# Joining two heads' exponentials and the small query blocks' maxima in a transformer layer on eight cores

### What is the reference?

```python
q, k, v = project(layernorm(x))            # q and k with RoPE
scores = einsum('bkgqd,bkvd->bkgqv', q, k) / sqrt(16)
probs = softmax(where(causal, scores, min))
x = x + layernorm(einsum('bkgqv,bkvd->bkgqd', probs, v) @ Wo.T)
h = layernorm(x) / 128
inter = trunc(clip(silu(h @ Wg.T) * (h @ Wu.T) * 128, -128, 127))
out = x + layernorm(trunc(clip((inter @ Wd.T) * 128, -128, 127)))
```

### What was edited?

The six exponentials of a pair become three, each over two PSUM banks (one for each head). The maximum banks go from three to two, and the score banks from three single ones to two pairs. Blocks 3 and 2 keep one maximum unit for each head; block 1 has one product and one reduction for both heads, and so has block 0. A pair has six maximum units as before, and an "SM" step now has two score units and two maximum units. The transposes "T" stand after the second of three steps instead of the fourth of six, and "O" 1 ahead of both "W" 0 products instead of between them. The position of some weight splits moves with the steps.

```diff
--- before.py
+++ after.py
@@ -66,12 +66,11 @@
 K_BANK, Q_BANK, V_BANK = (4, 5), (6, 7), 0
 KT_BANK = ((1, 2), (3, 4))
 QT_BANK = (5, 6, 7, 5)
-MAX_BANK = (1, 2, 3)
-S_BANK, PV_BANK, T_BANK = (4, 5, 6), 0, 7
-NU = 3
-PU = 2 * NU
+MAX_BANK = (1, 2)
+S_BANK, PV_BANK, T_BANK = ((3, 4), (5, 6)), 0, 7
+PU = 6
 PARTS = ((0,), (1,), (2, 3))
-SU = 2 * len(PARTS)
+SU = len(PARTS)
 PROB0 = [sum(S - P * i for i in range(kb)) for kb in range(TB + 1)]
 WO_BANK, O_BANK, OT_BANK, X2_BANK, DN_BANK = (3, 4), (1, 2), (5, 6), (6, 7), (6, 1)
 GU_BANK, QT2_BANK, WARM_BANK = ((2, 3), (4, 5)), (7, 0), 7
@@ -79,26 +78,26 @@
 
 WARM_LOAD, WARM_WO, WARM_NORM = (17, 4, 0, 0), 2, 10
 
-T_AFTER = 3
-
-
-LEAD = 5
-ATTENTION = [("M", 0), ("M", 1), ("M", 2), ("P", 2), ("M", 3), ("Q", 2), ("M", 4), ("P", 3), ("M", 5), ("Q", 3), ("M", 6), ("M", 7),
-             ("T", 0)] + [("M", PU + u) for u in range(2, LEAD)]
+T_AFTER = 1
+
+
+LEAD = 4
+ATTENTION = [("M", 0), ("M", 1), ("P", 2), ("M", 2), ("Q", 2), ("M", 3), ("P", 3), ("M", 4), ("Q", 3), ("M", 5), ("M", 6), ("M", 7),
+             ("T", 0), ("M", 8), ("M", 9)]
 for j in range(NPAIR - 1):
     for i in range(SU):
-        u = (j + 1) * PU + LEAD + i
+        u = (j + 1) * PU + LEAD + 2 * i
         ATTENTION += [("SM", j, i, u) if u < NPAIR * PU else ("S", j, i)]
-        ATTENTION += [("V", 0, i)] * (j == 2 and i < TB) + [("T", j + 1)] * (i == T_AFTER)
-ATTENTION += [("S", 3, i) for i in range(3)] + [("O", 0), ("S", 3, 3), ("V", 1, 0), ("S", 3, 4), ("S", 3, 5)]
-ATTENTION += [("V", 1, 1), ("V", 1, 2), ("OT", 0), ("V", 1, 3), ("W", 0, 0), ("O", 1), ("W", 0, 1)]
+        ATTENTION += [("V", 0, kb) for kb in ((0,), (1, 2), (3,))[i] if j == 2] + [("T", j + 1)] * (i == T_AFTER)
+ATTENTION += [("S", 3, 0), ("O", 0), ("S", 3, 1), ("V", 1, 0), ("S", 3, 2), ("V", 1, 1)]
+ATTENTION += [("V", 1, 2), ("OT", 0), ("V", 1, 3), ("O", 1), ("W", 0, 0), ("W", 0, 1)]
 
 
 GU_EARLY, GU_LATE = [[f"gu{c}{k}" for c in cs for k in range(KD)] for cs in ((0, 1), (2, 3))]
 LATE_ALONG = 2
 WD_SPLIT = [f"wd{i}" for i in range(len(WD_CUT) - 1)]
 
-BETWEEN = {(0, 1): "gu03", (0, 3): "gu10", (1, 1): "gu11", (1, 3): "gu12", (2, 1): "gu13", (3, 0): "gu20", (3, 1): "gu21"}
+BETWEEN = {(0, 0): "gu03", (0, 1): "gu10", (1, 0): "gu11", (1, 1): "gu12", (2, 0): "gu13", (3, 0): "gu20", (3, 1): "gu21"}
 SCALAR = [("T", 0)]
 for j in range(NPAIR):
     for i in range(SU):
@@ -276,6 +275,10 @@
 
             return w_loaded[name[:3] if name[:2] == "gu" else name[:2]]
 
+        def max_unit(i):
+
+            return ((i % 2,), TB - 1 - i // 2) if i < 4 else ((0, 1), 5 - i)
+
         def max_bank(u):
             return MAX_BANK[u % len(MAX_BANK)]
 
@@ -439,10 +442,10 @@
                     act.activation(qT[rows, j, :], ps[rows, T_BANK, :], ACT.Copy).then_inc(mt_copied, 1)
                 elif step[0] == "E":
                     _, j, i = step
-                    n, (half, pair), (part, e) = j * SU + i, divmod(j, 2), divmod(i, 2)
-                    o, end = PROB0[PARTS[part][0]], PROB0[PARTS[part][-1] + 1]
+                    n, (half, pair), banks = j * SU + i, divmod(j, 2), S_BANK[(j * SU + i) % len(S_BANK)]
+                    o, end = PROB0[PARTS[i][0]], PROB0[PARTS[i][-1] + 1]
                     act.wait_ge(score_psum, n + 1)
-                    act.activation(probs[half][:, 2 * pair + e, o:end], ps[:, S_BANK[n % len(S_BANK)], 0:end - o],
+                    act.activation(probs[half][:, 2 * pair:2 * pair + 2, o:end], ps[:, banks[0]:banks[1] + 1, 0:end - o],
                                    ACT.Exp, scale=float(SCALE)).then_inc(exp_done, 1)
                 elif step[0] == "O":
                     half = step[1]
@@ -593,17 +596,10 @@
 
             for j in range(NPAIR):
                 for u in range(j * PU, (j + 1) * PU):
-                    e, kind = divmod(u - j * PU, NU)
-                    src, m = bank(max_bank(u)), mx[j]
+                    heads, qb = max_unit(u - j * PU)
                     dve.wait_ge(max_psum, u + 1)
-                    if kind < 2:
-                        qb = TB - 1 - kind
-                        dve.tensor_reduce(m[:, qb, e:e + 1], src[:, 0:(qb + 1) * P], AX.X, ALU.max,
-                                          negate=True).then_inc(max_read, 1)
-                    else:
-                        dve.tensor_reduce(m[:, 1, e:e + 1], src[:, 0:2 * P], AX.X, ALU.max, negate=True)
-                        dve.tensor_reduce(m[:, 0, e:e + 1], src[:, 2 * P:3 * P], AX.X, ALU.max,
-                                          negate=True).then_inc(max_read, 1)
+                    dve.tensor_reduce(mx[j][:, qb, heads[0]:heads[-1] + 1], bank(max_bank(u))[:, 0:(qb + 1) * P * len(heads)].rearrange(
+                        "p (e n) -> p e n", e=len(heads)), AX.X, ALU.max, negate=True).then_inc(max_read, 1)
 
                 dve.wait_ge(max_read, (j + 1) * PU)
                 if j >= 2:
@@ -819,33 +815,31 @@
 
             def max_waits(u):
 
-                g, kind, k = u // NU, u % NU, max_bank(u)
-                if kind == 0:
-                    pe.wait_ge(qt_copied, g // 2 + 1)
+                j, i = divmod(u, PU)
+                if i == 0:
+                    pe.wait_ge(qt_copied, j + 1)
                 if u == 0:
                     pe.wait_ge(kt_act, 4)
                     pe.wait_ge(kt_dve, 4)
                     pe.wait_ge(masks_ready, 4)
-
-                before = [v for v in range(u) if max_bank(v) == k]
-                if before:
-                    pe.wait_ge(max_read, before[-1] + 1)
+                if u >= len(MAX_BANK):
+                    pe.wait_ge(max_read, u - len(MAX_BANK) + 1)
 
             def max_products(u):
 
-                g, kind, k = u // NU, u % NU, max_bank(u)
-                j, e = g // 2, g % 2
-                for i, qb in enumerate((TB - 1 - kind,) if kind < 2 else (1, 0)):
-                    n, o = max(qb + 1, 2) * P, i * 2 * P
-                    pe.matmul(ps[:, k, o:o + n], qT[:, j, qb * P:(qb + 1) * P], kT[:, j, e, 0:n],
-                              start=(i == 0), stop=False, skip_group_check=True)
+                j, i = divmod(u, PU)
+                heads, qb = max_unit(i)
+                n = qb + 1
+                pe.matmul(blocks(max_bank(u), n * len(heads)).rearrange("p (e k) q -> p e k q", k=n),
+                          qT[:, j, qb * P:(qb + 1) * P],
+                          kT[:, j, heads[0]:heads[-1] + 1, 0:n * P].rearrange("p e (k q) -> p e k q", q=P),
+                          start=True, stop=False, skip_group_check=True)
 
             def max_mask(u):
 
-                kind, k = u % NU, max_bank(u)
-                n, o = (1, (TB - 1 - kind) * P) if kind < 2 else (2, P)
-                pe.matmul(ps[:, k, o:o + n * P].rearrange("p (b q) -> p b q", b=n), identb[:, 0, :], maskb[:, 0:n, :],
-                          start=False, stop=True, skip_group_check=True).then_inc(max_psum, 1)
+                heads, qb = max_unit(u % PU)
+                pe.matmul(blocks(max_bank(u), TB)[:, qb:(qb + 1) * len(heads):qb + 1, :], identb[:, 0, :],
+                          maskb[:, 0:len(heads), :], start=False, stop=True, skip_group_check=True).then_inc(max_psum, 1)
 
             def score_waits(j, i):
 
@@ -860,24 +854,26 @@
 
             def score_products(j, i):
 
-                k, (part, e) = S_BANK[(j * SU + i) % len(S_BANK)], divmod(i, 2)
-                for kb in PARTS[part]:
-
-                    dst, src = blocks(k, TB)[:, 0:TB - kb, :], blocks_of(qT[:, j, kb * P:S])
-                    if kb == TB - 1:
-                        dst, src = blocks(k, TB)[:, 2:4, :], src.broadcast_to([P, 2, P])
-                    pe.matmul(dst, kT[:, j, e, kb * P:(kb + 1) * P], src, start=(kb < TB - 1), stop=False,
-                              skip_group_check=True)
-
-            def score_mask(j, i):
-
-                k, n = S_BANK[(j * SU + i) % len(S_BANK)], len(PARTS[i // 2])
-                pe.matmul(blocks(k, TB)[:, 0:2 * n - 1:2, :], maskb[:, 0, :], identb[:, 0:n, :], start=False, stop=True,
-                          skip_group_check=True).then_inc(score_psum, 1)
+                for e, k in enumerate(S_BANK[(j * SU + i) % len(S_BANK)]):
+                    for kb in PARTS[i]:
+
+                        dst, src = blocks(k, TB)[:, 0:TB - kb, :], blocks_of(qT[:, j, kb * P:S])
+                        if kb == TB - 1:
+                            dst, src = blocks(k, TB)[:, 2:4, :], src.broadcast_to([P, 2, P])
+                        pe.matmul(dst, kT[:, j, e, kb * P:(kb + 1) * P], src, start=(kb < TB - 1), stop=False,
+                                  skip_group_check=True)
+
+            def score_masks(j, i):
+
+                n = len(PARTS[i])
+                for k in S_BANK[(j * SU + i) % len(S_BANK)]:
+                    ins = pe.matmul(blocks(k, TB)[:, 0:2 * n - 1:2, :], maskb[:, 0, :], identb[:, 0:n, :], start=False,
+                                    stop=True, skip_group_check=True)
```

(13 more changed lines are left out.)

### What does the profiler show before the change?

The page is one execution under the profiler, slowest core; times in us unless marked ns, Lnnn a source line. Parts: engine busy times, 40 slices in busy tenths (PEclk is TensorE's granted clock), DMA queues, the critical chain, the costliest instruction groups (busy, mean ns, idle before and its releaser), DMA issues.

```text
span 94.2 us, 1506 instructions; the slowest of 8 cores (93.1 to 94.2 us)
## 1 busy us (share of the span) xinstructions
PE 80.7 (86%) x540; PEld 63.0 (67%) x540; DVE 69.3 (74%) x173; ACT 50.1 (53%) x90; POOL 30.1 (32%) x45
## 2 busy tenths in 40 slices
PE   4992999999999997979996978997999999997300
PEld 1350899999887775753563456643999999996200
DVE  4647805699796996978999924799979999470790
ACT  5002525285896599995789665883802222262310
POOL 7950095364017739696694000000000000000000
PEclk9999759999999999999999999999999999999955
DMA  1979999999999999991000000000000000000003
GB/s 23 184 231 354 286 307 329 325 349 329 309 327 321 320 383 319 325 323 51 0 0 0 0 0 0 7 0 0 0 0 0 7 0 0 0 0 0 0 3 111
DMA packets 2599, 13.02 MB, mean 138 GB/s; under 512 B 288, under 2 KB 800, under 8 KB 1696
## 3 DMA queue, kind: packets, MB, share of 16 engines
q1 hardware_dynamic: 2448, 12.80, 43.7%
q10 hardware_dynamic: 144, 0.13, 0.4%
HBM read 12.66 MB, written 0.26 MB: 137 GB/s over the span
## 4 chain that ended last, share of the span: by engine, by line
PE 63%; ACT 13%; DVE 11%; DMA 7%; issue 2%; SPq 1%; DVEq 0%; ACTq 0%
PE ps L979 16%; PE ps L745 13%; DMA x<-x 7%; PE ps L740 6%; PE ps L992 6%; PE ps L886 5%; ACT probs L445 5%; PE ps L869 4%; PE ps L840 4%; ACT guh L382 3%; PE ps L908 2%; ACT qT L439 2%; PE ps L772 2%; DVE stats L651 2%; PE ps L896 1%
## 5 line engine op out<-in xcount | busy, mean ns | idle before, releaser
L351 POOL TENSOR_TENSOR gul<-gu_raw,guh 128x256 fp32r<-128x256 f32 x24 | 19.6, 845 | 11.7 <-ACT guh L382 11.7
L445 ACT ACTIVATE probs<-ps 128x384 f32<-128x384 f32 (+1 forms) x24 | 11.9, 529 | 3.0 <-PE ps L875 2.8
L869 PE MATMUL ps<-qT,kT 128*128 128x256 f32 (+2 forms) x32 | 10.9, 392 | 1.1 <-ACT qT L439 1.1
L788 PE MATMUL ps<-warm 128*128 128x512 bf16 x33 | 9.1, 426 | 1.3 <-POOL warm L318 1.3
L601 DVE TENSOR_REDUCE mx<-ps 128x1 f32<-128x512 f32 (+1 forms) x16 | 9.3, 618 | 0.9 <-PE ps L847 0.9
L840 PE MATMUL ps<-kT,qT 128*128 128x256 f32 (+2 forms) x32 | 9.4, 354 | 0.0
L869 PEld LDWEIGHTS ps<-qT,kT 128*128 128x128 f32 x32 | 5.4, 190 | 4.6 <-ACT qT L439 1.6
L624 DVE TENSOR_TENSOR wdl<-wd_raw,wdh 128x1536 fp32r<-128x1536 f32 (+1 forms) x4 | 7.3, 1829 | 0.1
L382 ACT ACTIVATE guh<-gu_raw 128x768 fp32r<-128x768 f32 x8 | 6.7, 842 | 0.7 <-DMA gu_raw<-gu 0.7
L788 PEld LDWEIGHTS ps<-warm 128*128 128x128 bf16 x33 | 3.5, 108 | 5.4 <-issue 1.7
L359 ACT ACTIVATE sd<-mv,epsc 128x1 f32<-128x1 f32 x7 | 2.0, 292 | 9.1 <-DVE mv L513 9.1
(11 more groups left out here) (108 smaller groups left out, 187.8 us busy)
## 6 DMA issues: line engine op xcount, KB each, us to landing
gu_raw<-gu SPq DMA_DIRECT2D x2, 1536.0 KB, 16.1
wd_raw<-wd SPq DMA_DIRECT2D x1, 2816.0 KB, 15.4
gu_raw<-gu SPq DMA_DIRECT2D x1, 1408.0 KB, 25.0
x<-x SPq DMA_DIRECT2D x4, 256.0 KB, 5.6
wq<-wq SPq DMA_DIRECT2D x1, 1024.0 KB, 9.3
wo_raw<-wo SPq DMA_DIRECT2D x1, 1024.0 KB, 20.9
gu_raw<-gu SPq DMA_DIRECT2D x1, 1024.0 KB, 27.7
wk<-wk SPq DMA_DIRECT2D x1, 256.0 KB, 6.6
```

The costliest lines, as they stand in the source:

```text
L351: ins = pool.tensor_tensor(lo[:, cols], raw[:, cols], hi[:, cols], ALU.subtract)
L445: act.activation(probs[half][:, 2 * pair + e, o:end], ps[:, S_BANK[n % len(S_BANK)], 0:end - o], ACT.Exp, scale=float(SCALE)).then_inc(exp ...
L788: pe.matmul(bank(WARM_BANK), warm[:, 0:P], warm[:, :], start=True, stop=True)
L869: pe.matmul(dst, kT[:, j, e, kb * P:(kb + 1) * P], src, start=(kb < TB - 1), stop=False, skip_group_check=True)
```

### How long did it take before?

| | |
|---|---|
| measured time (median of 3) | 95.82 us (95.81 to 95.83) |
| the profiled execution: time, span | 96.31 us, 94.2 us (cores 93.1 to 94.2) |
| busy: PE, PEld, DVE, ACT, POOL | 80.7, 63.0, 69.3, 50.1, 30.1 us |
| chain that ended last, by engine | PE 63%, ACT 13%, DVE 11%, DMA 7% |
| exponentials (L445), 24 | 11.9 us busy, mean 529 ns |
| maxima of blocks 3 and 2 (L601), 16 | 9.3 us busy, mean 618 ns |
| score products (L869), 32 | 10.9 us busy, mean 392 ns |
| maximum products (L840), 32 | 9.4 us busy, mean 354 ns |

### What was expected?

The prediction took a hand-off in turns between ScalarE and TensorE, not one engine, to bound the attention stage. Its terms, +0.15 - 0.45 - 0.4 + 0.35 = -0.35 us, gave 95.5 us, range 94.9 to 96.2 us.

### What happened to the run time?

New time over old: 1.008, so slower.

| kernel | time, median | ratio to the kernel before (95% interval) |
|---|---|---|
| before | 95.81 us (95.41 to 95.83, 5 runs) | 1 |
| changed | 96.51 us (96.23 to 96.77, 5 runs) | 1.008 (1.0051 to 1.0109) |

The change costs 0.7 us. The forecast was 95.5 us, with 94.9 to 96.2 as its range: the wrong side.

A forecast was written before the change was run, and what follows sets the result against it.

The forecast's parts named there:

- Start of a pair: Attention stage, pair's start: joined exponential waits for both heads' products and masks, starts near 38.1 us; +0.15 us, once.
- the strongest way to slower: Two maximum banks, two units per step: TensorE waits for VectorE, each pair grows 0.3 us or more; 96.5 us; slower 0.26.
- Merging exponentials saves ScalarE next to nothing: ScalarE in attention: joined first exponential 1.0 us, the two others 0.76 us, against two 384-wide ones in 0.76 us before.
- Last maxima's transposes ahead of a V block: TensorE: the last maxima's transposes now precede the fourth probability-times-V block, which took 0.43 us; -0.45 us.
- Last pair: Split weight copy no longer parts both heads' first exponentials; V product starts earlier, ScalarE runs without waits; -0.4 us.
- The order at the end: Second half's transposes precede the first output product, TensorE idles for ScalarE's copy, output products delay last o transposes; +0.35 us.

### Why was the prediction wrong?

The main cause is the third PSUM bank that the maxima gave up. With two banks and two units in a step, the second maximum product waits until VectorE has read the last unit of the step before, and the score masks, hence the exponentials, stand behind that product on TensorE. With a third bank given back and all else of the change kept, the stretch from the first maximum product to the last o transposes (those of the normalised attention output, "OT" 1) falls from 34.61 to 33.18 us (33.76 before the change), and the ratio to the kernel before goes from 1.008 (1.0051 to 1.0109) to 0.988 (0.980 to 0.996). Taking the bank from the kernel before, and nothing else, makes that kernel 1.9% slower (1.0131 to 1.0248). The hold on the score masks is one of two paths: with the masks ahead of the waiting products the exponential started 0.87 us after the score product instead of 1.59, but the stretch fell only to 34.26 us, as the maxima still came late and the transposes of pair 2's maxima waited 0.71 us for them. There the split of these maxima on VectorE took 1.27 us instead of 0.34, beside GpSimd's work; no run takes that part out.

- **Start of a pair: the step that failed.** The forecast put the joined exponential 1.24 us after the pair's first score product, from the spacing of products that waited for nothing, and charged 0.15 us, once. Measured were 1.59 us, and 0.24, 0.40 and 0.67 us lost up to pair 0, in pair 0 and in pair 1: 1.31 us. The spacing was right for products that don't wait: with the third bank the exponential starts 1.23 us after, and the three losses are 0.04, 0.05 and 0.12 us. What was left out is the wait for VectorE's reads of the step before. On the profiled core the score product starts at 36.95 us; VectorE began these two reads at 36.91 us and they take 1.02 us, so the second maximum product could not start before 37.93 us, 0.98 us after the score product. It started at 37.98; by the spacing alone its turn came at about 0.8 us after. The wait comes back in the following steps, 0.41 us in the next one and 0.15 in the one after, and so the cost comes in every pair and not once.
- **The wait was named, and priced as unlikely.** As the strongest way to slower, the forecast had TensorE waiting for VectorE ahead of the score masks, 0.3 us or more in each pair, and 96.5 us. The time was 96.51. That it came to this figure is partly chance: the tail, which this story gave nothing, did give back. A bank count can be held against the order of the steps: a product of unit u waits for the read of u-2 with two banks, and in a step with two units u-2 and u-1 were both released at the end of the step before, so VectorE's two reads lie on TensorE's path.
- **Merging exponentials saves ScalarE next to nothing: right, as far as it was run.** Two exponentials again, in place of each joined one, left the stage at 34.58 us against 34.61, and the first one started 1.53 us after the score product, hardly earlier than 1.59. That run had two maximum banks, with which ScalarE waits for the score masks. ScalarE's busy time in them fell from 11.9 to 10.6 us, and none of that showed at the end of the stage.
- **Last maxima's transposes ahead of a V block: right, a little less.** 0.36 us came back, 0.45 were forecast. With the third bank it is 0.70 (4.24 us from pair 2's first score product to them, 4.94 before); that the last two maximum products wait no longer would explain it.
- **Last pair: right in kind, half in size.** As the split copy of a weight no longer parts the two heads' first exponentials, 0.4 us were forecast between the last maxima's transposes and the first o transposes; 0.21 came (7.49 to 7.28). The V product does start earlier (3.84 us after those transposes on the profiled core, 4.33 before), but the last score products stand behind it on TensorE, and ScalarE waits 0.20 us for the last mask.
- **The order at the end: right in kind, too large.** 0.35 us were forecast for the transposes of the second half going ahead of both output products; the step from the first to the last o transposes grew by 0.11 (4.32 to 4.43). TensorE does idle 1.23 us ahead of them. But in the kernel before, the last o transposes had been held by VectorE's normalisation behind these transposes, not by the second output product; that path became shorter. This reading is from the two traces; the old order was not run with the rest of the change.

The terms with their measured sizes: 1.31 - 0.36 - 0.21 + 0.11 = +0.85 us, against +0.7 in the time. With the third bank the same terms make 0.21 - 0.70 - 0.21 + 0.12 = -0.58 us, where -0.35 was forecast: the sign that was expected, with other sizes.

The Trainium skill, "Perfetto Trace Analysis", section "Optimization Strategy", says that the same gap repeating for a stretch on the engine that should be saturated can mean that there isn't SBUF or PSUM enough for the next tile. The trace agrees: between 30 and 46 us TensorE's waits for VectorE's reads, 0.41 us and then 0.15 or 0.16, come back in the pairs 0 and 1, four waits of 1.1 us in all; with the third bank one of 0.2 us was left, ahead of pair 0.

### What carries over to other kernels?

When a change takes a buffer out of a ring, count how many units are released together, and put the reader's time for all of them between two uses of a bank; the spacing of products in a trace where they never waited doesn't hold any more. One unit at a time is no safeguard: the kernel before, with one unit in a step, lost 2.08 us by the end of the stage when its third bank was taken. Look at what stands behind the waiting instruction in the engine's order: here the score masks of another stage were held by a wait that had nothing to do with them. If a merge costs a bank, price the bank first: here splitting the joined exponentials again moved the end of the stage by 0.03 us, and the bank was worth 1.43 us.

### What did the runs show of the hardware?

The small split of the maxima on VectorE (128x8, one cast and one subtraction) took 0.17 us each where GpSimd was idle. With the score masks put ahead of the waiting maximum products it took 0.62 and 0.65 us in the profiled core's pair 1, where GpSimd's weight subtractions (128x256, 0.73 us each) ran from 40.43 us on; all eight cores show it in two pairs. In the changed kernel the same split at 39.70 us fell in a pause of GpSimd (38.9 to 40.37 us). Counted from each core's first maximum product, the split came 0.5 us earlier and GpSimd's subtractions, which ScalarE's weight split releases, 1.35 us earlier, and the split then took 0.9 us more (1.27 against 0.34). In the kernel before, the cast took 0.52 us in two pairs and ended with GpSimd's row (38.99 and 38.97 us on the profiled core), and the subtraction behind it took 0.17.

The Trainium skill, "SBUF — State Buffer", section "Who interferes with whom", says that VectorE and GpSimd share a pair of ports; that an operation of VectorE with two inputs in SBUF contends with one of GpSimd that reads SBUF; and that a cast can run in a mode that uses both ports, where whoever issues first has the pair for its whole instruction and the other is blocked. The trace agrees with its 0.17 and 0.62 us; in which mode the cast ran no run here shows.
